# Writing a sixteen-sequence recurrent block as one program: pass boundaries, expert weights, tail slots and input quantisation

## The chip, the cores and the metric

The kernel runs on one core of a Trainium2 chip. The number of this study is the device time of one execution in microseconds (us), from the first to the last instruction of the program with what lies around it. Three executions of the kernel before took 4068.05, 4072.6 and 4076.78 us, so its median is 4072.6 us. A further execution was recorded with the hardware profiler; all rows of the trace are from that one.

## The reference, cut to what matters

Sixteen sequences of 512 tokens with 128 features go through two layers. Each layer adds a product of an attention branch and a gated feed-forward branch to its input. Everything is float32.

```python
x = L0_attn_inputs                                   # 16 x 512 x 128
xn = layernorm(x)
s = L0_attn(xn)      # 16 query heads, 4 key/value heads of 64, RMS norm of q and k, rotary, full softmax
g = silu(L0_moe(xn)) # 16 experts of width 64, 2 of 4 groups, 4 experts a token, and a shared one of 128
x = x + s * g
xn = layernorm(x)
s = L1_attn(xn)      # layernorm, 16 heads of 8 in overlapping windows of 64, blend, projection, layernorm, GELU MLP
g = silu(L1_fp4(xn)) # input and hidden activations rounded blockwise (16 elements) to an FP4 grid, width 352
x = x + s * g
```

The routing of layer 0 gives each token a weight for each of the 16 experts (zero for all but four). Each expert's hidden activations are multiplied by that weight before the down projection. The FP4 rounding of layer 1 takes the largest magnitude of a block of 16, scales by it, rounds to the grid and scales back.

## The kernel before, in words

The tokens of one sequence are four tiles of 128 partitions. The work of the 16 sequences is laid out as 18 **passes**. In the pass of index i three things run side by side on all engines: the *main* part of layer 0 for sequence i-1 (scores, softmax, values, experts, output), the *ahead* part of layer 0 for sequence i (layer norm, projections, RMS norm, rotary, so that its scores can begin with the next pass), and the *second* part, which is all of layer 1 for sequence i-2. The first pass has only the ahead part, the last one only the second part, and the passes next to them lack one part.

Each engine runs a program of its own, and the order in it is written by hand. `one_pass` holds for each engine a generator `layer0` that steps through 54 **slots** n, and a generator `layer1`; `both` interleaves them, two steps of layer 1 for each of the first 32 slots and one for each slot after that. What happens in which slot is a table of numbers at the head of the file:

- Slots 0 to 31 are the score slots. Slot n computes two score tiles of 128x512 (TensorE L989), their row maxima (VectorE L754), exp with row sums (ScalarE L533), in the next slot the transposes of both tiles (L996), copied back half by ScalarE (L541) and half by VectorE (L762), and two slots later the product with the values (L1010). Every fourth slot the reciprocal row sums are spread by GpSimd (L467), transposed (L978) and multiplied in (VectorE L746).
- In slots 8, 14, 16, 22 and 24 VectorE does the routing (L697 to L730).
- In slot 27 VectorE takes the layer-norm statistics of the sequence ahead (L673, L676), in slot 28 it normalises (L681), in slot 30 TensorE transposes it.
- In slot 32 (`TAIL`) TensorE transposes the routing weights, split in two parts `C2` (L1018), and ScalarE copies them to `CTS` (L569).
- Slots 33 to 48 are the tail. Slot 33+p projects tile p of the sequence ahead (L1036), p from 0 to 15. ScalarE squares it (L560) and copies its values (L565); VectorE sums the squares (L772) and does the rotary products and their sum (L777, L779, L782) into one of three buffers `T1`; GpSimd takes the root, as a multiply-add (L442) and a power of -0.5 over 128x5 (L443), and scales the tile (L458, L460); three slots later TensorE transposes it (L1026) and ScalarE copies it into `QKT` (L550).
- Slots 33 to 41 also hold the experts, one chunk c of two experts each and at last the shared one: gate and up products (L1041, L1044), for c below 8 a product of a 0/1 table `SEL` with `CTS` that spreads the two experts' weights over 128 partitions (L1049), SiLU (ScalarE L576), the copy of the spread weights to one of two buffers (ScalarE L582), the product of gate and up (VectorE L794) and the product with the weights (GpSimd L478).
- The down projections (L1058) follow in slots 43 to 46, the output projection of the attention (L1074) in slots 48 to 51, and at the end of slot 53 VectorE forms the layer's result (L803, L805) in `X1`.

Layer 1 starts in slot 0 with the statistics of `X1`. Its windowed attention is 16 pairs, one for each of the slots from 5 on (L1124, L1135, L1150 on TensorE; L856, L859, L870, L871 on VectorE; L614 on ScalarE). Its MLP and gated part follow from slot 25 on. The rounding of its input to FP4 is the generator `quantise` (L257 to L280), of which one step is taken in each of the pairs 1, 3, 4, 9, 11 and 12 (`XQ_AT`). The rounding of the hidden activations uses the same lines in slots 34 to 44.

PSUM has eight banks. Four of them go round among the users of layer 0 in the order in which `Plan` lists them, so each user waits until the fourth user before it has been read (`take`, `freed`).

Passes 0, 1, 16 and 17 are written out; passes 2 to 15 are the body of one hardware loop (`nc.Fori`). Each pass is a block of its own. At its end all engines meet, `clear` sets all semaphores to zero and an all-engine barrier follows. So every wait inside a pass counts from zero.

## Time and profile before

| what | value |
|---|---|
| median of three executions | 4072.6 us (4068.05 to 4076.78) |
| profiled execution, its own time | 4078.93 us |
| its span, first to last instruction | 4076.9 us |
| mean granted TensorE clock | 0.942 of full speed |
| TensorE busy | 3514.8 us (86%), 29577 products |
| VectorE busy | 2812.9 us (69%) |
| ScalarE busy | 2067.0 us (51%) |
| GpSimd busy | 1057.8 us (26%) |
| data moved by DMA | 24.07 MB |

The profile gives busy time, which leaves out waits, branches and semaphore work. Busy time of TensorE is no measure of how fast it works: the same product takes longer at a lower granted clock. Waits are read from the timeline, where a row gives the start, the time taken, the engine, the line and, in brackets, how long the engine had been idle and what released it. One pass of the loop body takes (3473.6 - 286.7) / 13 = 245.1 us by the first and last issue of its input load (L420). The pass that is looked at most closely here begins at 1511 us.

### The profile page before, as it was taken

To read this page: it belongs to the slowest core of one execution; us is meant where nothing else is said; L and a number is where in the kernel's file an instruction comes from. 1 tells how busy PE (TensorE), PEld (TensorE's weight loads), DVE (VectorE), ACT (ScalarE), POOL (GpSimd) and SP (SyncE) were. 2 spreads that over 40 slices of the span, in tenths; PEclk is the share of its full clock that TensorE was granted. 3 is DMA by queue.
4 is the path that set the end of the run, shared out by engine and by line. 5 is a ranking of instruction groups with operands and counts; after the bars stand their busy time and mean duration, and the time that the engine had idled before them with its cause. 6 is when DMAs were issued, how large, how long until landed. Compare 5 with 4: busy or idle time off the path is not lost. (4 is left out here: it accounts for less than half of the span.)

```text
span 4076.9 us, 80234 instructions
## 1 busy us (share of the span) xinstructions
PE 3514.8 (86%) x29577; PEld 2328.5 (57%) x29577; DVE 2812.9 (69%) x6223; ACT 2067.0 (51%) x4689; POOL 1057.8 (26%) x1502
## 2 busy tenths in 40 slices
PE   3989889898898989889898898989889898898976
PEld 1556556565555656566566555656566565556644
DVE  4667666776767767666776767677666776767654
ACT  1555545464554545545455554545545455554532
POOL 4050411505023050410505023050420505024010
PEclk8999989999899999999999899999989999999986
DMA  2000000000000000000000000000000000000000
GB/s 59 6 6 2 1 10 1 9 2 4 7 1 9 2 9 2 1 10 1 9 2 4 7 1 9 2 9 2 1 10 1 9 2 2 8 1 6 1 3 3
DMA packets 32435, 24.07 MB, mean 6 GB/s; under 512 B 4512, under 2 KB 30944, under 8 KB 32000
## 3 DMA queue, kind: packets, MB, share of 16 engines
q1 hardware_dynamic: 32000, 18.33, 1.5%
q8 instruction: 266, 4.36, 0.5%
q14 instruction: 169, 1.38, 0.1%
HBM read 14.13 MB, written 4.19 MB: 4 GB/s over the span
## 5 line engine op out<-in xcount | busy, mean ns | idle before, releaser
L533 ACT ACTIVATE ATT<-PS,NMX 128x512 f32<-128x512 f32 x1024 | 694.0, 683 | 629.7 <-DVE NMX L754 626.7
L754 DVE TENSOR_REDUCE NMX<-PS 128x1 f32<-128x512 f32 x1024 | 653.0, 679 | 380.4 <-PE PS L989 379.8
L989 PE MATMUL PS<-QKT 64*128 64x512 f32 x2048 | 624.6, 690 | 163.6 <-issue 81.0
L996 PEld LDWEIGHTS PS<-ID,ATT 128*128 128x128 f32 x4096 | 458.7, 146 | 499.4 <-issue 471.8
L996 PE MATMUL PS<-ID,ATT 128*128 128x128 f32 x4096 | 599.1, 289 | 75.1 <-ACT CXT L521 72.1
L467 POOL COPY GSIL<-REC 128x512 f32<-128x512 f32 x128 | 78.4, 613 | 2227.3 <-DVE REC L751 2227.3
L1010 PE MATMUL PS<-ATT,VE 128*64 128x128 f32 x8192 | 571.8, 283 | 7.4 <-DVE CXT L746 7.4
L1010 PEld LDWEIGHTS PS<-ATT,VE 128*64 128x64 f32 x8192 | 453.7, 140 | 60.8 <-issue 52.5
L614 ACT ACTIVATE WATT<-WATT 128x512 f32<-128x512 f32 x256 | 161.5, 631 | 526.7 <-DVE WATT L859 400.4
L762 DVE COPY ATT<-PS 128x512 f32<-128x512 f32 x512 | 349.2, 682 | 44.7 <-PE PS L996 43.2
L989 PEld LDWEIGHTS PS<-QKT 64*128 64x128 f32 x2048 | 172.2, 199 | 332.1 <-issue 212.4
L443 POOL TENSOR_TENSOR RS<-RS,HALF 128x5 f32<-128x5 f32 x256 | 317.8, 1242 | 21.3
L541 ACT ACTIVATE ATT<-PS 128x512 f32<-128x512 f32 x512 | 303.7, 594 | 0.0
L856 DVE TENSOR_REDUCE MX<-PS 128x8 f32<-128x512 f32 x192 | 132.7, 691 | 175.8 <-PE PS L1124 172.4
L1036 PE MATMUL PS<-WQKV,XNA 128*128 128x384 f32 x512 | 225.5, 524 | 32.8 <-DVE ATT L782 32.2
L550 ACT ACTIVATE QKT<-PS 128x384 f32<-128x384 f32 x256 | 125.7, 491 | 242.6 <-PE PS L1026 242.6
L772 DVE TENSOR_REDUCE SS<-SQ 128x5 f32<-128x320 f32 x256 | 124.4, 486 | 167.9 <-ACT VE L565 124.6
L1026 PE MATMUL PS<-ID,ATT 128*128 128x128 f32 x768 | 133.9, 285 | 91.0 <-DVE ATT L782 73.1
L460 POOL TENSOR_TENSOR ATT<-ATT,RS 128x320 f32<-128x320 f32 x256 | 203.9, 797 | 20.0
L533 ACT ACTIVATION_READ_ACCUMULATOR ATT<-PS,NMX 128x1 f32 x1024 | 201.0, 196 | 0.0
L1150 PE MATMUL PS<-VB,WATT 128*64 128x18 f32 x4096 | 172.6, 218 | 22.8 <-DVE WATT L859 20.0
L1150 PEld LDWEIGHTS PS<-VB,WATT 128*64 128x64 f32 x4096 | 148.5, 143 | 70.0 <-issue 70.0
(196 smaller groups left out, 5805.2 us busy)
## 6 DMA issues: line engine op xcount, KB each, us to landing
X<-in_x SPq DMA_DIRECT2D x32, 256.0 KB, 3.0
out<-X1B SPq DMA_DIRECT2D x16, 256.0 KB, 2.3
WQKV<-in_wqkv SPq DMA_DIRECT2D x1, 768.0 KB, 4.4
WG<-in_wg_t SPq DMA_DIRECT2D x1, 576.0 KB, 5.9
WU<-in_wu_t SPq DMA_DIRECT2D x1, 576.0 KB, 6.9
WD<-in_wd_t SPq DMA_DIRECT2D x1, 576.0 KB, 8.0
WO<-in_wo_t SPq DMA_DIRECT2D x1, 512.0 KB, 5.2
W<-in_w SPq DMA_DIRECT2D x2, 256.0 KB, 3.3
```

The source lines that it names most:

```text
L443: return pool.tensor_tensor(dst, dst, HALF[:, 0:dst.shape[1]], ALU.pow)
L460: pool.tensor_tensor(qk, qk, wide(RS[:, i, :], DH), ALU.mult)\
L533: act.activation(PR[:, u % NP, :], PS[:, plan.bank("scores", u), :], ACT.Exp, bias=NMX[:, u:u + 1], accum_out=SUM[:, u:u + 1]).then_inc(s. ...
L541: act.activation(PT[:, v % NP, :], PS[:, plan.bank("probs", v), :], ACT.Copy)\
L614: act.activation(PX[:, q % 2, :, :, :], PX[:, q % 2, :, :, :], ACT.Exp)\
L754: dv.tensor_reduce(NMX[:, u:u + 1], PS[:, plan.bank("scores", u), :], AX.X, ALU.max, negate=True).then_inc(s.neg_max, 1)
L762: dv.tensor_copy(PT[:, v % NP, :], PS[:, plan.bank("probs", v), :])\
L989: pe.matmul(PS[:, banks[half], :], QKT[rows, g, j % 2, t * P:(t + 1) * P], QKT[rows, g, 2, :], start=True, stop=True).then_inc(s.s_psum, 1)
L996: last = pe.transpose(PS[:, bank, k * P:(k + 1) * P], PR[:, v % NP, k * P:(k + 1) * P], ID[:, :])
L1010: last = pe.matmul(PS[DH * half:DH * half + DH, BO, t * P:(t + 1) * P], VE[:, g, k, :], PT[:, (2 * i + half) % NP, k * P:(k + 1) * P], sta ...
L1036: pe.matmul(PS[:, bank, 0:GW], XNA[:, t * P:(t + 1) * P], WQKV[:, g, :], start=True, stop=True).then_inc(s.proj_psum, 1)
L1150: last = pe.matmul(PS[WIN * bk:WIN * bk + WIN, BL1[w % 2], at:at + 18], PTS[:, v % 2, r, a2, WIN * bk:WIN * bk + WIN], VB[par][:, 2 * m + ...
```

## The change

It does five things.

1. **One program.** The loop, the blocks, `clear` and the barriers between passes are gone; each engine has one program in which all 18 passes stand one after the other. Semaphores are never cleared; `Plan` carries in `past` how far each had counted, and every wait adds that. Where a barrier had kept order, a wait is added: TensorE waits in slot 2 for the last result (`x1_ready`), since `BO` holds it, and at the head of each group of scores and values for the copies of the pass before; GpSimd waits for `x1_ready` before it first spreads row sums and for `stored` before it copies `X1`; VectorE waits for `logit_exp` before routing. The order of the four PSUM banks goes on from pass to pass.
2. **Expert weights by DMA.** `SEL`, its products and ScalarE's copies are gone. The weights are transposed as plain float32 into `CTS` (16x512) in slot 28 (`WEIGHTS`) instead of 32, stored to DRAM, and SyncE loads each expert's row back to 64 partitions, two DMAs a chunk, into four buffers that lie in `X`, `XN`, `GSIL` and `R2`.
3. **Roots of two tiles at once.** GpSimd takes the roots of tiles p-1 and p together (128x10) in the slots of odd p, and scales tile p-1 in slot 33+p. `T1` has four buffers, and a tile is transposed four slots after its projection (`TURN`).
4. **Input quantised later.** The six steps of `quantise` for the input of layer 1 are taken behind the normalisation of `R2`, one in that step of layer 1 and one in each of the next five, with other scratch tiles.
5. **Loads.** SyncE loads the next `X` once the experts of the pass before have used it.

```diff
-NORM, XTURN = 27, 30
+NORM, XTURN, WEIGHTS = 27, 30, 28
-TURN = {n + 3: p for n, p in PROJ.items()}
+TURN = {n + 4: p for n, p in PROJ.items()}
...
+        rope = (4 * (GH + 1) + GH) * DH
+        EXPD = [t[:, :, :].rearrange("p t h -> p (t h)") for t in (X, XN, GSIL, R2)]
...
-        def clear():
-            nc.sync.sem_clear(range(body_sems[0].num, body_sems[-1].num + 1))
-            nc.all_engine_barrier(sem_only=True)
...
 # SyncE
+                for plan in passes:
+                    past = plan.past
+                    if plan.ahead:
+                        if plan.index >= 1:
+                            sp.wait_ge(s.ln_done, past.ln_done)
+                        if plan.index >= 2:
+                            sp.wait_ge(s.h_ready, past.h_ready)
+                        sp.dma_start(X[:, :, :], x[plan.nxt, :, :].rearrange("(t p) h -> p t h", p=P))\
...
+                        sp.wait_ge(s.comb_t, past.comb_t + 1)
+                        sp.dma_start(weights, CTS[:, :]).then_inc(s.comb_stored, 16)
+                        sp.wait_ge(s.comb_stored, past.comb_stored + 16)
+                        for c in range(NCH):
+                            i = c % 4
+                            if c == 0 and plan.ahead:
+                                sp.wait_ge(s.ln_done, past.ln_done + 1)
+                            elif c == 1 and plan.ahead:
+                                sp.wait_ge(s.xt_psum, past.xt_psum + 1)
+                            elif c == 2:
+                                sp.wait_ge(s.sums_psum, past.sums_psum + H // 2)
+                            elif c == 3 and plan.second:
+                                sp.wait_ge(s.s1_ready, past.s1_ready + 1)
+                            elif c >= 4:
+                                sp.wait_ge(s.h_ready, past.h_ready + c - 3)
+                            for e in range(2):
+                                sp.dma_start(EXPD[i][IM * e:IM * e + IM, :], weights[2 * c + e].partition_broadcast(IM))\
+                                    .then_inc(SPREAD[i], 16)
...
 # GpSimd
-                                pool.wait_ge(s.sumsq, p + 1)
-                                rstd(RS[:, i, :], SS[:, i, :], 1.0 / DH, 1e-6).then_inc(s.rstd_qk, 1)
+                        p = plan.proj.get(n, 0)
+                        if p % 2 == 1:
+                            pool.wait_ge(s.sumsq, past.sumsq + p + 1)
+                            two = slice((p - 1) % 4, (p - 1) % 4 + 2)
+                            rstd(RS[:, two, :].rearrange("p i h -> p (i h)"),
+                                 SS[:, two, :].rearrange("p i h -> p (i h)"),
+                                 1.0 / DH, 1e-6).then_inc(s.rstd_qk, 1)
+                        if n - 1 in plan.proj:
+                            p = plan.proj[n - 1]
...
-                                pool.wait_ge(s.weights_copied, c + 1)
-                                pool.tensor_tensor(HC[c], HH[:, c % 2, :], EXPD[c % 2], ALU.mult)\
+                            pool.wait_ge(SPREAD[c % 4], past.spread + 32 * (c // 4 + 1))
+                            pool.tensor_tensor(HC[c], HH[:, c % 2, :], EXPD[c % 4], ALU.mult)\
...
 # ScalarE
-                                    act.activation(EXPD[c % 2], PS[:, plan.bank("expand", c), :], ACT.Copy)\
-                                        .then_inc(s.weights_copied, 1)
...
 # VectorE
-                            if q in XQ_AT and next(xq, OVER) == OVER:
-                                dv.sem_inc(s.xq_ready, 1)
...
                         normed(1, R2, XL).then_inc(s.ln_done1, 1)
+                    xq = quantise(dv, ch, XN1[:, :, :], QB, QA, XS)
+                    next(xq)
                         for _ in range(5):
                             yield
+                        if next(xq, OVER) == OVER:
+                            dv.sem_inc(s.xq_ready, 1)
...
 # TensorE
+                            if i == 0 and plan.index >= 2:
+                                pe.wait_ge(s.x1_ready, past.x1_ready)
...
-                                    pe.matmul(PS[:, bank, :], SEL[:, c, :], CTS[:, :], start=True, stop=True)\
-                                        .then_inc(s.expand_psum, 1)
...
-        one_pass(None, None, 0)
-        one_pass(0, None, 1)
-        with nc.Fori(1, B - 1) as b:
-            one_pass(b, b - 1, b + 1)
-        one_pass(B - 1, B - 2, None)
-        one_pass(None, B - 1, None)
+                for plan in passes:
+                    both(layer0(plan) if plan.main or plan.ahead else None, layer1(plan) if plan.second else None)
```

What this does to the order of instructions is seen best at three places. The first is VectorE from the end of one pass to the start of the next, before:

```order
L803 TENSOR_TENSOR GSIL<-GSIL,PS 128x512
L805 TENSOR_TENSOR X<-X,GSIL 128x512
L408 UNCONDITIONAL_BRANCH
L1230 REGISTER_ALU
L1230 COMPARE_AND_BRANCH
L667 UNCONDITIONAL_BRANCH
L673 BN_STATS ST<-X 128x6 x4
L676 BN_AGGR MV<-ST 128x2 x4
L754 TENSOR_REDUCE NMX<-PS 128x1 x2
```

and with the change:

```order
L839 TENSOR_TENSOR GSIL<-GSIL,PS 128x512
L841 TENSOR_TENSOR X<-X,GSIL 128x512
L708 BN_STATS ST<-X 128x6 x4
L711 BN_AGGR MV<-ST 128x2 x4
L788 TENSOR_REDUCE NMX<-PS 128x1 x2
```

The same arithmetic stands there without the branches, and without the barrier that stood between them. The second place is GpSimd in the tail, two tiles before:

```order
L442 TENSOR_SCALAR RS<-SS 128x5
L443 TENSOR_TENSOR RS<-RS,HALF 128x5
L458 TENSOR_TENSOR ATT<-ATT,RS 128x64
L460 TENSOR_TENSOR ATT<-ATT,RS 128x320
L478 TENSOR_TENSOR ATT<-WATT,GSIL 128x512
L442 TENSOR_SCALAR RS<-SS 128x5
L443 TENSOR_TENSOR RS<-RS,HALF 128x5
L458 TENSOR_TENSOR ATT<-ATT,RS 128x64
L460 TENSOR_TENSOR ATT<-ATT,RS 128x320
L478 TENSOR_TENSOR ATT<-WATT,R 128x512
```

and with the change:

```order
L466 TENSOR_SCALAR RS<-SS 128x10
L467 TENSOR_TENSOR RS<-RS,HALF 128x10
L488 TENSOR_TENSOR ATT<-ATT,RS 128x64
L490 TENSOR_TENSOR ATT<-ATT,RS 128x320
L510 TENSOR_TENSOR ATT<-WATT,XN 128x512
L488 TENSOR_TENSOR ATT<-ATT,RS 128x64
L490 TENSOR_TENSOR ATT<-ATT,RS 128x320
L510 TENSOR_TENSOR ATT<-WATT,GSIL 128x512
```

One pair of root instructions of twice the width stands for two pairs. The third place is VectorE behind the normalisation of `R2` (slot 25), with the change:

```order
L716 TENSOR_SCALAR XL<-R,MV,RSTD 128x128 x4
L282 TENSOR_REDUCE FH<-XN 128x4x8
L286 TENSOR_SCALAR FH<-FH 128x4x8
L287 RECIPROCAL FH<-FH 128x4x8
L288 TENSOR_SCALAR FH<-FH 128x4x8
L291 TENSOR_TENSOR KP<-XN,FH 128x4x128
L780 TENSOR_TENSOR CXT<-CXT,PS 128x512
L788 TENSOR_REDUCE NMX<-PS 128x1 x2
L796 COPY ATT<-PS 128x512
L296 TENSOR_SCALAR WATT<-KP 128x4x128
L298 TENSOR_SCALAR WATT<-WATT 128x4x128
L302 TENSOR_TENSOR KP<-KP,WATT 128x4x128
```

Before, the normalisation (L681 there) was followed at once by the product L746 and the maxima L754 of the next slot; the six steps stood in slots 6 to 17. The rest of them (one L302, and L305) now stands behind the maxima of slot 27.

## Rows read from the trace of the kernel before

**Rows 1.** The page: busy time of each engine.
```profile
PE 3514.8 (86%) x29577; PEld 2328.5 (57%) x29577; DVE 2812.9 (69%) x6223; ACT 2067.0 (51%) x4689; POOL 1057.8 (26%) x1502
```

**Rows 2.** Busy time by stage: the first pass's tail, then four stages of one pass.
```profile
core 0: us, PE busy (x) PEld busy (x) DVE busy (x) ACT busy (x) POOL busy (x), PEclk, DMA share, GB/s
59.80:102.90 43.10, 26.80 (x79) 14.04 (x78) 26.54 (x61) 15.07 (x43) 37.12 (x62) 0.66 0.00 1
1542.00:1621.80 79.80, 72.46 (x821) 48.24 (x822) 64.90 (x153) 46.83 (x109) 1.84 (x3) 0.98 0.01 2
1640.00:1662.00 22.00, 21.05 (x161) 13.66 (x160) 12.22 (x37) 13.31 (x26) 3.69 (x5) 1.00 0.00 1
1688.40:1725.50 37.10, 28.92 (x87) 13.34 (x86) 33.39 (x62) 19.76 (x44) 32.54 (x43) 1.00 0.00 1
1725.50:1752.00 26.50, 26.42 (x215) 24.51 (x213) 18.11 (x35) 11.37 (x28) 20.42 (x31) 1.00 0.04 11
```

**Rows 3.** Timeline where the loop goes back.
```profile
1506.35 1.95 PE L1074 MATMUL PS<-WO,CXT 128*128 128x128 f32 x16
1509.11 0.69 DVE L805 TENSOR_TENSOR X<-X,GSIL 128x512 f32<-128x512 f32 x1
1513.71 0.87 DVE L673 BATCH_NORM_STATS2 ST<-X 128x6 f32<-128x128 f32 x4 [3.91 <-issue]
1514.56 3.59 PE L989 MATMUL PS<-QKT 64*128 64x512 f32 x8 [6.26 <-issue]
1514.62 0.38 DVE L676 BATCH_NORM_AGGREGATE MV<-ST 128x2 f32<-128x6 f32 x4
1516.66 1.29 DVE L754 TENSOR_REDUCE NMX<-PS 128x1 f32<-128x512 f32 x2 [1.67 <-PE PS L989]
1522.50 2.08 PE L989 MATMUL PS<-QKT 64*128 64x512 f32 x4 [2.89 <-ACT ATT L533]
```

**Rows 4.** Timeline at a pass boundary outside the loop.
```profile
3713.90 0.69 DVE L805 TENSOR_TENSOR X<-X,GSIL 128x512 f32<-128x512 f32 x1
3715.51 0.87 DVE L673 BATCH_NORM_STATS2 ST<-X 128x6 f32<-128x128 f32 x4 [0.92 <-PEq L380]
```

**Rows 5.** Granted clock in short stretches behind the loop's boundary.
```profile
1524.00:1526.00 2.00, 2.00 (x9) 1.49 (x8) 1.29 (x2) 0.70 (x3) 0.00 (x0) 0.50 0.00 0
1564.00:1568.00 4.00, 3.99 (x48) 3.09 (x48) 1.86 (x4) 2.26 (x6) 0.00 (x0) 0.70 0.00 0
```

**Rows 6.** GpSimd's groups, shapes kept apart: count, busy us, mean ns.
```profile
L443 POOL TENSOR_TENSOR RS<-RS,HALF 128x5 f32<-128x5 f32 x256 | 317.8, 1242 | 21.3
L443 POOL TENSOR_TENSOR RSTD<-RSTD,HALF 128x4 f32<-128x4 f32 x64 | 64.8, 1012 | 5.3
L442 POOL TENSOR_SCALAR RS<-SS 128x5 f32<-128x5 f32 x256 | 64.4, 251 | 117.2 <-DVE SS L772 99.6
```

**Rows 7.** Timeline of the tail slots.
```profile
1708.90 0.48 DVE L772 TENSOR_REDUCE SS<-SQ 128x5 f32<-128x320 f32 x1 [0.59 <-DVE KP L266]
1714.15 1.14 DVE L782 TENSOR_TENSOR ATT<-ATT 128x320 f32<-128x320 f32 x1
1715.44 0.52 PE L1026 MATMUL PS<-ID,ATT 128*128 128x128 f32 x3 [1.14 <-DVE ATT L782]
```

**Rows 8.** Timeline of the score slots with input quantisation, and of slots 26 to 28.
```profile
1558.34 0.68 DVE L266 TENSOR_TENSOR R<-XN,XL 128x512 f32<-128x512 f32 x1
1564.01 0.63 PE L996 MATMUL PS<-ID,ATT 128*128 128x128 f32 x4 [2.10 <-ACT CXT L521]
1654.61 1.29 DVE L754 TENSOR_REDUCE NMX<-PS 128x1 f32<-128x512 f32 x2 [3.85 <-PE PS L989]
1660.43 0.69 DVE L892 TENSOR_TENSOR RES<-PS,R 128x512 f32<-128x512 f32 x1 [3.94 <-PE PS L1188]
```

**Rows 9.** DMA issues: count, KB each, us to landing.
```profile
X<-in_x SPq DMA_DIRECT2D x32, 256.0 KB, 3.0
WD<-in_wd_t SPq DMA_DIRECT2D x1, 576.0 KB, 8.0
```

More of the change, by code:

```diff
@@ L131, in bank, with plans @@
[L131 to L132 removed]
+                uses.append((self.index, "proj", self.proj[n]))
+            if self.main and n in MOE:
+                uses += [(self.index, "gate", MOE[n]), (self.index, "up", MOE[n])]
+            if self.ahead and n == LOGIT:
+                uses.append((self.index, "logits", 0))
+    def bank(self, kind, i):
+        return BR[self.uses.index((self.index, kind, i)) % len(BR)]
+def plans():
+    past = {name: 0 for counts in (MAIN, AHEAD, SECOND) for name in counts}
+    uses, some = [], lambda b: b if 0 <= b < B else None
+    return [Plan(i, past, uses, some(i - 1), some(i), some(i - 2)) for i in range(B + 2)]
@@ new lines, in layer1 @@
+                    ch.link(dv.scalar_tensor_tensor(fo, fo, 0.5, S1[:, :, :].rearrange("p t h -> p (t h)"),
+                                                    ALU.mult, ALU.mult))
+                    dv.tensor_tensor(OUT[:, :, :], X1B[:, :, :], fo.rearrange("p (t h) -> p t h", t=NT), ALU.add)\
+                        .then_inc(s.out_ready, 1)
+                    yield
+                for plan in passes:
+                    both(layer0(plan) if plan.main or plan.ahead else None, layer1(plan) if plan.second else None)
@@ new lines, in layer1 @@
+                    yield
+                    pe.wait_ge(s.fht_ready, past.fht_ready + 3)
+                    for t in range(NT):
+                        for c, (a, n) in enumerate(FCH):
+                            last = pe.matmul(PS[:, b0_, t * P:(t + 1) * P], FHT[0:n, c, t * P:(t + 1) * P],
+                                             WFD[0:n, c, :], start=(c == 0), stop=(c == 2))
+                    last.then_inc(s.fd_psum, 1)
+                    yield
+                for plan in passes:
+                    both(layer0(plan) if plan.main or plan.ahead else None, layer1(plan) if plan.second else None)
```

1596 lines of the change are left out of this document (789 added, 807 removed).

## Prediction

> **What bounds the kernel now.** I read the page first, then busy time by stage, then the timeline of one pass from boundary to boundary. The page says TensorE is busy 86% and VectorE 69% of the span [rows 1], and neither number says what ends a stage. The stages do [rows 2]. In the score slots that carry a pair of layer 1, TensorE is busy 72.5 of 79.8 us: it is nearly the bound, and what it idles is waits for a late VectorE or ScalarE. In slots 25 to 28 it is busy 21.1 of 22.0 us, and VectorE has room (12.2 us). In the nine slots with experts it is otherwise: TensorE 28.9 of 37.1 us, VectorE 33.4 and GpSimd 32.5. Those slots belong to VectorE and GpSimd. In the rest of the tail TensorE is the bound again (26.4 of 26.5 us). Between passes nobody works: TensorE ends its last product at 1506.35 + 1.95 = 1508.30, and the first row maxima of the next pass start at 1516.66 [rows 3].
>
> All sums are made against the profiled execution, 4078.9 us (span 4076.9, so 2.0 us lie around it). It is 6.3 us above the median of 4072.6; I take that off at the end. A change under 0.2% (8 us) could not be told from none.
>
> **The change, part by part.**
>
> *Boundaries.* VectorE adds the last result from 1509.11 to 1509.80. Then come block end, barrier, semaphore clear and jump back, and the statistics of layer 1 start at 1513.71, after 3.91 us that the trace calls issue [rows 3]. Statistics and aggregate end at 1514.62 + 0.38 = 1515.00, and the maxima could begin, but TensorE, which restarted at 1514.56, delivers only at 1516.66. With the change TensorE goes on to the scores at 1508.3, without waiting for the result (that wait stands in slot 2), and they are done while VectorE still adds. So VectorE alone sets the time: 1509.80 + 0.05 (its link wait) + 1.29 (statistics to end of aggregate) gives maxima at 1511.15 instead of 1516.66, 5.5 us sooner. The loop goes back 13 times: 71 us. At the boundaries outside the loop the gap between the two VectorE rows is only 3715.51 - 3714.59 = 0.92 us [rows 4]; there are four, worth about 0.8 each: 3 us. Together **74 us**. Both ends: the four cheap ones bound a boundary from below (0.8), the whole stretch 1508.30 to 1516.66 from above (8.4); I take 5.5 because VectorE's own chain is unchanged and stands in the rows.
>
> The difference between 3.91 us in the loop and 0.92 outside is the jump. The Trainium skill (Runtime: NRT & Kernel Launch, Instruction fetch mechanics) says that instructions are fetched ahead strictly in sequence and that a taken branch to a page outside the window stalls until it is fetched; the trace agrees, with 3.0 us more where the loop goes back.
>
> What is late next: TensorE still waits in slot 1 for exps, since in slots 0 and 1 VectorE does two layer norms beside the maxima. It now waits 2.89 us there, and the clock is at half speed (0.50, the 1.2 GHz level) around 1524 to 1526 [rows 3, 5]. I let this stay.
>
> *Expert slots.* Removed per chunk: one product of TensorE and one copy of ScalarE, neither of which is the bound here; cost nothing, gain nothing directly. But the expanded weights were the fifth user of four banks a slot. In the old rotation the transposes of the next slot inherited the bank of the projection and waited for the rotary sum (1.14 us of idle TensorE in the row shown), and the next projection stood behind them [rows 7]. With four users a slot, the transposes have a bank of their own, and the projection starts directly at the end of the rotary sum. That takes about 0.35 us (three transposes) out of the chain L782, L1026, L1036, L560, L565, L772, which left VectorE idle 0.59 us in the slot shown. Six slots idle like that: 2.1 us. GpSimd: a power over 128x5 takes 1.24 us on average, over 128x4 1.01 [rows 6]. A width of 10 lies between 1.24 (width free) and 2.48 (two of them); the slope of 0.16 to 0.23 us a column puts it near 2.1. With one L442 of 0.25 saved per two tiles GpSimd gains (2 x 1.49 - 2.35) / 2 = 0.31 us a tile, about 2.8 us over nine slots. That removes part of the overlap in which VectorE's rows are stretched (L782 1.14 us where 0.49 is usual [rows 7]; four such rows in this stretch, 2.6 us together): I take 1.1. Sum 3.2 us a pass, in 15 passes **48 us**. Ends: 0 (VectorE stays the bound with all of its work) and 5.8 (all of its idle time and most stretching gone) a pass, so 0 to 87 us. In the first pass the tail is GpSimd's alone (37.1 busy of 43.1 us [rows 2]): 16 tiles by 0.31 gives **5 us**.
>
> The rule of the Trainium skill that speaks against this (SBUF — State Buffer, Who interferes with whom) is that GpSimd and VectorE share a port pair under an exclusive lock, held for a whole instruction, and that a VectorE instruction with two SBUF inputs is caught by it. That is a rival below.
>
> *New waits of the DMA path.* For chunks 4 to 7 SyncE waits for the product of chunk c-4, then issues two loads; they are needed four slots later, some 4 x 3.9 = 15.6 us. The input load of 256 KB lands in 3.0 us, the slowest large load, among a crowd, in 8.0 [rows 9]. Hidden, with 7 us to spare even then. Chunks 0 and 1 are issued before slot 31, chunks 2 and 3 at slot 33, with two slots (8 us) to go. The store and the wait for it stand behind slot 28. The output store queues behind chunk 7, which is issued before slot 41; harmless. Transposing the weights in slot 28 as plain float32 costs TensorE some 0.2 us more than in slot 32: **-2 us** in all.
>
> *Input quantisation.* The six steps are 5.0 us of VectorE a pass (the row shown is one of four of 0.68 us [rows 8]). They leave slots where TensorE waits for VectorE or for ScalarE behind it. At 1564.01 TensorE had idled 2.10 us, and the steps L266 and the routing stood ahead of what was late; then the clock fell (0.70 over the next 4 us [rows 5], costing 1.6 us in the products there). The other steps have smaller waits behind them. I count 0.3 + 0.7 + 0.7 + 0.7 us for the steps in slots 6, 8, 14 and 16, nothing for 9 and 17, where VectorE waited for TensorE, and a third of the clock's price: 2.9 us a pass, 15 passes, **44 us**. Where they go, VectorE idles 3.85 us ahead of the maxima of slot 27 and 3.94 ahead of L892 [rows 8], both behind TensorE; 5 us fit. Ends: 0 and 5.0 + 1.6 = 6.6 a pass, 0 to 99 us. The last pass has layer 1 alone, where pairs are a plain chain with VectorE in it: **3 us**.
>
> Sum: 74 + 48 + 5 - 2 + 44 + 3 + 1 (fewer setup copies) = 173. 4078.9 - 173 - 6.3 = 3899.6; **3900 us**.
>
> **The rivals.**
>
> *TensorE stays warm.* If the shorter gap also keeps the clock up in slots 1 to 3, the 6 us that it works there at half speed [rows 5] shrink by 3, and slot 9's dip goes fully (1 us): 4 us a pass in 13 passes, 3848 us. For it: the cold start at 1514.56 (eight products in 3.59 us) surely goes. Against: the wait of 2.89 us stays, and a wait of 2.10 was enough for a fall at 1564 [rows 5, 8].
>
> *Only the barriers pay.* The longer power holds VectorE's rotary sum longer; the row stretched to 1.14 us beside a power of up to 1.5 would be stretched by 0.85 more beside one of 2.35, in every second tile, and eats the 3.2 us of the expert slots; the quantisation only moves waits. By the lock rule named above this is what would happen. Then 4078.9 - 74 - 9 - 6.3 = 3990 us. For it: VectorE is busy 90% there whatever happens. Against: GpSimd holds the port for less time in all, and the idle 0.59 us is no matter of ports.
>
> *The loads are late, and it is slower.* The weights of each chunk make a round through SyncE and DRAM. It decides once the time from product c-4 to landing passes 15.6 us. Two times four chunks hang on it one behind the other, so to lose more than the 173 us the sum gains, 11.6 us a pass, the round must take 27 us; at 30 us it is 4078.9 - 6.3 - 173 + 15 x 14.4 = 4116 us. For it: 16 loads a pass, each 64 times the same 2 KB row, whose like the trace has only in the crowded setup. Against: 8.0 us is the slowest landing in the trace.
>
> *The change does little*, because TensorE's 3515 busy us hide it: within 8 us of 4073. The boundary rows speak plainly against it.
>
> **How the numbers follow.** Forecast 0.60, warm clock 0.20, barriers only 0.14, late loads 0.03, no difference 0.02, and 0.01 slower in some other way. The forecast's own spread, by the ends of its two wide terms, is some 50 us to either side. The range reaches down through the warm case and up most of the way to barriers only: 3825 to 3980. Faster 0.94, same 0.02, slower 0.04.
>
> **What would show it.** Right: pass boundaries where TensorE's scores follow the output projection within 0.5 us and maxima start about 2.9 us after it; a pass of about 233 us instead of 245.1; nine expert slots in 34 us; the power over 128x10 near 2.1 us; weights landed before GpSimd asks, so no wait of L510 for a DMA; VectorE's waits ahead of slot 27's maxima and of the sum behind the MLP (3.85 and 3.94 us) shrunk, TensorE still at 95% there. Wrong: GpSimd waiting for DMA, the rotary sum stretched beyond 1.5 us, new idle time of TensorE in slots 26 to 28, or a fetch stall in the straight program.

## The result, and the profile after

The changed kernel takes 3931.2 us (median of 4 executions, 3928.35 to 3931.56), the kernel before 4070.3 us beside it: a ratio of 0.9658, 95% interval 0.9639 to 0.9677. The forecast was 3900 with a range of 3825 to 3980. The profiled spans are 4076.9 and 3929.1 us, 147.8 apart, at mean granted clocks of 0.942 and 0.962.

The page of the changed kernel: the busy row, which answers to [rows 1], and two kinds of DMA issue, with count, KB each and us to landing, beside [rows 9].

```profile
PE 3401.4 (87%) x29449; PEld 2281.7 (58%) x29449; DVE 2842.7 (72%) x6189; ACT 1990.4 (51%) x4561; POOL 985.5 (25%) x1246
...
X<-in_x SPq DMA_DIRECT2D x32, 256.0 KB, 2.9
X<-weights SPq DMA_DIRECT2D x64, 128.0 KB, 2.9
```

TensorE is busy 113 us less. The 128 products that are gone, those with `SEL`, had 63 us of this in the kernel before:

```profile
L1049 PE MATMUL PS<-CTS,SEL 32*128 32x512 f32 x128 | 63.2, 494 | 0.0
```

The other 50 us go with the higher clock. The spread of the weights lands in 2.9 us, and no load of it comes late, as GpSimd's rows will show. DMA moves 57.3 MB instead of 24.1.

Busy time by stage in the changed kernel, to be read against [rows 2]: the first pass's tail (from its first to past its last sum of squares), the same fifteen score slots with pairs, slots 25 to 28, and the nine expert slots.

```profile
core 0: us, PE busy (x) PEld busy (x) DVE busy (x) ACT busy (x) POOL busy (x), PEclk, DMA share, GB/s
57.21:96.00 38.79, 25.50 (x80) 14.11 (x78) 29.27 (x64) 15.03 (x44) 33.14 (x44) 0.74 0.00 1
1479.23:1555.57 76.34, 70.83 (x821) 47.29 (x822) 60.25 (x143) 46.86 (x109) 1.85 (x3) 1.00 0.01 2
1573.78:1597.34 23.56, 21.13 (x161) 13.66 (x160) 17.64 (x47) 13.30 (x26) 3.69 (x5) 1.00 0.00 1
1623.50:1659.40 35.90, 27.39 (x78) 12.79 (x77) 33.98 (x61) 14.81 (x35) 28.91 (x31) 0.95 0.13 39
```

The 821 products of those score slots, which took 79.8 us, take 76.3: TensorE is busy 70.8 us instead of 72.5, at a clock of 1.00, and idles 5.5 instead of 7.3. The 161 products of slots 25 to 28 take 23.6 us instead of 22.0. TensorE is busy as long there as before, so these 1.56 us are new waits. In the expert slots VectorE is busy 34.0 of 35.9 us, 95%. In the first tail the two windows begin at different places; from the first to the last sum of squares it is 33.9 us instead of 39.2.

GpSimd's groups, shapes kept apart (count, busy us, mean ns, idle before them and its releasers), against [rows 6]:

```profile
L467 POOL TENSOR_TENSOR RS<-RS,HALF 128x10 f32<-128x10 f32 x128 | 256.8, 2006 | 10.7
L467 POOL TENSOR_TENSOR RSTD<-RSTD,HALF 128x4 f32<-128x4 f32 x64 | 64.8, 1012 | 5.3
L510 POOL TENSOR_TENSOR ATT<-WATT,X 128x512 f32<-128x512 f32 x32 | 49.9, 1559 | 119.9 <-DVE WATT L830 119.9
```

The power over 128x10 takes 2.01 us. GpSimd's product with the weights in `X` waits 119.9 us in all, those with the other three buffers 5.3 together, all of it for VectorE and none for a DMA.

The boundary between two passes on VectorE's and TensorE's timeline (start, us, idle before and releaser), against [rows 3]:

```profile
1448.88 1.95 PE L1115 MATMUL PS<-WO,CXT 128*128 128x128 f32 x16
...
1451.09 1.99 PE L1030 MATMUL PS<-QKT 64*128 64x512 f32 x8
1451.65 0.69 DVE L841 TENSOR_TENSOR X<-X,GSIL 128x512 f32<-128x512 f32 x1
1452.48 0.87 DVE L708 BATCH_NORM_STATS2 ST<-X 128x6 f32<-128x128 f32 x4
1453.39 0.38 DVE L711 BATCH_NORM_AGGREGATE MV<-ST 128x2 f32<-128x6 f32 x4
1453.69 1.26 DVE L788 TENSOR_REDUCE NMX<-PS 128x1 f32<-128x512 f32 x2
1455.30 1.30 PE L1037 MATMUL PS<-ID,ATT 128*128 128x128 f32 x8 [2.23 <-ACT ATT L572]
...
1460.08 2.08 PE L1030 MATMUL PS<-QKT 64*128 64x512 f32 x4 [3.48 <-ACT ATT L572]
```

The scores start 0.26 us behind the output projection and take 1.99 us where they took 3.59; from the last add to the maxima it is 2.04 us instead of 7.55. TensorE then idles 2.23 and 3.48 us, and its clock falls all the same, as the windows of slots 1 to 3 show, against [rows 5]:

```profile
1458.00:1460.00 2.00, 0.00 (x0) 0.00 (x0) 2.00 (x4) 1.51 (x5) 1.89 (x3) 0.57 0.40 116
1460.00:1462.00 2.00, 1.92 (x4) 0.53 (x4) 1.40 (x4) 0.42 (x1) 0.55 (x1) 0.50 0.00 0
```

To place the rest of the gain I took the start of each slot's maxima, and of each sum of squares in the tail, from VectorE's timeline, for passes 4 to 15, and averaged the slots' lengths. A pass is 9.7 us shorter:

| part of a pass | before to after, us |
|---|---|
| slot 0 (the boundary) | -5.49 |
| slots 1 and 3 | +0.28 |
| slots 2 and 4 to 25 | -4.69 |
| slot 26 | +1.56 |
| nine expert slots and the step into them | -1.87 |
| rest of the tail | +0.50 |

Of the 147.8 us, 12.3 lie before the first result (285.06 to 272.80 us), 135.3 between first and last result, 0.3 behind it.

### The profile page after: what moved, and what is told of

It reads as the page before. It is cut to its first block, busy times and chain, and to the rows that moved or that the text cites. A ratio compares the mean times of both kernels' runs of the same rounds, so it can differ in the third digit from the quotient of the medians.

```text
span 3929.1 us, 79077 instructions
## 1 busy us (share of the span) xinstructions
PE 3401.4 (87%) x29449; PEld 2281.7 (58%) x29449; DVE 2842.7 (72%) x6189; ACT 1990.4 (51%) x4561; POOL 985.5 (25%) x1246
## 4 chain that ended last, share of the span: by engine, by line
PE 51%; DVE 30%; issue 10%; ACT 6%; POOL 2%; DVEq 0%; DMA 0%; POOLq 0%; ACTq 0%
PE PS L1030 9%; PE PS L1055 8%; PE PS L1037 8%; DVE NMX L788 4%; PE PS L1192 3%; PE PS L1166 3%; PE PS L1115 3%; DVE WATT L895 2%; ACT ATT L572 2%; PE PS L1080 2%; PE PS L1177 2%; DVE ATT L811 2%; DVE MX L892 2%; DVE ATT L813 2%; PE PS L1230 2%
## 5 line engine op out<-in xcount | busy, mean ns | idle before, releaser
L1037 PEld LDWEIGHTS PS<-ID,ATT 128*128 128x128 f32 x4096 | 449.4, 144 | 495.9 <-issue 444.8
L1037 PE MATMUL PS<-ID,ATT 128*128 128x128 f32 x4096 | 588.0, 285 | 88.8 <-ACT CXT L557 54.4
L1030 PE MATMUL PS<-QKT 64*128 64x512 f32 x2048 | 589.7, 654 | 84.8 <-ACT ATT L572 78.8
L1055 PE MATMUL PS<-ATT,VE 128*64 128x128 f32 x8192 | 557.8, 278 | 7.5 <-DVE CXT L780 7.5
L1055 PEld LDWEIGHTS PS<-ATT,VE 128*64 128x64 f32 x8192 | 441.9, 138 | 60.7 <-issue 57.1
L1030 PEld LDWEIGHTS PS<-QKT 64*128 64x128 f32 x2048 | 162.9, 189 | 240.1 <-issue 119.4
L467 POOL TENSOR_TENSOR RS<-RS,HALF 128x10 f32<-128x10 f32 x128 | 256.8, 2006 | 10.7
L599 ACT ACTIVATE SQ<-PS 128x320 f32<-128x320 f32 x256 | 112.0, 437 | 185.7 <-PE PS L1080 185.1
L1087 PE MATMUL PS<-XNT,WG 128*128 128x512 f32 x288 | 161.7, 645 | 39.4 <-DVE ATT L816 37.6
L895 DVE TENSOR_TENSOR WATT<-PS,MX 128x512 f32<-128x512 f32 x256 | 177.0, 691 | 8.7
```

Source lines behind the costliest of these rows:

```text
L467: return pool.tensor_tensor(dst, dst, HALF[:, 0:dst.shape[1]], ALU.pow)
L895: last = dv.tensor_tensor(PX[:, i, :, :, :], sc, wide(mx, WIN), ALU.subtract)
L1030: pe.matmul(PS[:, banks[half], :], QKT[rows, g, j % 2, t * P:(t + 1) * P], QKT[rows, g, 2, :], start=True, stop=True).then_inc(s.s_psum, 1)
L1037: last = pe.transpose(PS[:, bank, k * P:(k + 1) * P], PR[:, v % NP, k * P:(k + 1) * P], ID[:, :])
L1055: last = pe.matmul(PS[DH * half:DH * half + DH, BO, t * P:(t + 1) * P], VE[:, g, k, :], PT[:, (2 * i + half) % NP, k * P:(k + 1) * P], sta ...
```

## The experiments

All times are medians beside the kernel before on the same chip. Its own executions spread over 11 to 22 us in each group, those of the changed kernel over 3, so kernels made from the changed one are compared with 3931.2 us, and single slots with its slots. The changed kernel was not run again beside them. Slot n stands for the time from the maxima of slot n-1 to those of slot n.

### Undoing the parts one by one

**The quantisation back between the pairs.**

```diff
+XQ_AT = (1, 3, 4, 9, 11, 12)
...
-                    xq = quantise(dv, ch, XN1[:, :, :], QB, QA, XS)
-                    next(xq)
...
+                        if q in XQ_AT and next(xq, OVER) == OVER:
+                            dv.sem_inc(s.xq_ready, 1)
```

> The changed kernel with one part undone: the quantisation of the input goes back between the pairs of heads (1, 3, 4, 9, 11, 12), with the scratch tiles it had there. The pass of the changed kernel is 235.5 us and shows slots 7, 10, 11, 15, 17 and their like shorter by 5.2 us in all and slot 26 longer by 1.56 us. Theory (the move pays by the VectorE time that it takes out of the pairs, less what it costs behind slot 26): +3.6 us in each of 15 passes, +54 us, near 3985 us; the forecast's own figure was 2.9, +44 us. Rival (the pairs were shortened by the other parts and the move only carried waits elsewhere): 0 to +15 us, at most 3946 us.

Measured: 3978.9 us (ratio 0.9766, 0.9749 to 0.9784), +47.8: 6 short of the theory's 54, and not the rival. The slots say more (passes 4 to 15). Slot 26 gets its 1.56 us back; slots 4 to 25 lose 5.15 us, and slot 3 gains 0.19. Of the 5.15, slots 10 and 11 together lose 3.16, and that is not VectorE's work. Windows of this kernel between the maxima of slots 9, 10 and 11, first in the pass at 273.67 us, then in the one at 1705.46:

```profile
323.03:329.13 6.10, 5.22 (x62) 3.77 (x63) 4.62 (x9) 3.61 (x9) 0.00 (x0) 1.00 0.00 0
329.13:333.55 4.42, 4.42 (x57) 2.94 (x55) 3.63 (x8) 2.95 (x8) 0.00 (x0) 1.00 0.01 4
```

```profile
1754.07:1761.92 7.85, 6.96 (x53) 4.23 (x54) 4.63 (x10) 3.62 (x9) 0.00 (x0) 0.62 0.00 1
1761.92:1767.76 5.84, 5.84 (x64) 4.36 (x65) 3.73 (x9) 2.95 (x8) 0.00 (x0) 0.92 0.01 3
```

It is the same work, and VectorE and ScalarE are busy as long. At a granted clock of 1.00 the two slots take 10.52 us; with a stretch at the lower level (0.62 and 0.92 on average) they take 13.69. In the kernel before, the 15 passes with these slots show 10.52 once, 12.09 once, 13.7 twelve times and 15.20 once. In the changed kernel all fifteen show 10.5. So of 5.15 us a pass, 2.0 are VectorE's work that stood ahead of TensorE's, and 3.2 are the clock that fell behind it. Between the kernel before and the changed one slots 10 and 11 gained 2.8.

**Single roots.**

```diff
-                        if p % 2 == 1:
+                        if n in plan.proj:
...
-                            two = slice((p - 1) % 4, (p - 1) % 4 + 2)
+                            rstd(RS[:, p % 4, :], SS[:, p % 4, :], 1.0 / DH, 1e-6).then_inc(s.rstd_qk, 1)
```

> The changed kernel with one part undone: GpSimd takes the root of each tile by itself (two powers over 128x5 in place of one over 128x10); everything else stays. In the changed kernel one power over 128x10 takes 2.0 us and one over 128x5 took 1.2 us in the kernel before, eight more of them in a pass. Theory (in the expert slots VectorE's own work is the bound, 34.0 of 35.9 us busy, and GpSimd follows): +0.5 to 1 us a pass, and 5 to 7 us more in the first pass, where no expert work lies beside it: +13 to +20 us, near 3948 us. Rival (GpSimd's roots hold the projection of Q, K and V back, as the forecast had it): 2.8 us a pass and the first pass, near +48 us, 3979 us.

Measured: 3931.8 us (0.9649, 0.9632 to 0.9667), +0.6. Both were wrong on the sum. The trace shows two effects that cancel. The first result comes 5.8 us later: 4.1 in the first pass's tail, the rest in the tail of the next pass, which has no layer 1 beside it. Later passes are 0.2 to 0.3 us shorter on average, 4.9 us in all. VectorE's busy time in the nine slots is nearly the same as with two-tile roots (33.9 us in the pass shown, 33.8 on average, for 34.0), though distributed otherwise:

```profile
2333.65:2369.31 35.66, 25.68 (x76) 12.15 (x75) 33.90 (x61) 14.53 (x35) 31.16 (x42) 1.00 0.13 38
```

The clock is 1.00 here, and 0.95 in the changed kernel's expert slots. With single roots, four of the passes 2 to 15 have 1.00 there and take 35.66 us, the other ten have 0.95 and take 36.0 to 36.4. So about half a microsecond of this stage goes with a short clock fall in it. The kernel before has it too, in all of these passes but the one of [rows 2], whose nine slots take 37.1 us where the others take 37.5 to 37.8.

**The old rotation of the banks.** `Plan` lists a dummy user in the place of the spread weights, whose turn is skipped.

```diff
+                if MOE[n] < NCH:
+                    uses.append((self.index, "none", MOE[n]))
```

> The changed kernel with the rotation of the PSUM banks in the nine expert slots as it was before, when the transpose of the weights took a turn of its own: one turn is skipped in each slot, with no instruction added, so that a projection takes its bank back from a different user. Theory of the forecast (the chain through the banks gave 2.1 us a pass): +2.1 us in each of 15 passes, +31 us, near 3962 us. Rival (VectorE's own 34.0 us of work bound these slots before and after, and the banks never did): 0, within 4 us of 3931.

Measured: 3954.7 us (0.9707, 0.9689 to 0.9724), +23.5: with the forecast's mechanism, three quarters of its size, and against the rival. TensorE's groups in the nine expert slots of one pass (busy us, mean ns, idle before them and what ended it), here with the old rotation, 2343.41 to 2381.46:

```profile
L1085 PE MATMUL PS<-WQKV,XNA 128*128 128x384 f32 x20 | 9.2, 543 | 4.1 <-DVE ATT L818 4.1
L1075 PE MATMUL PS<-ID,ATT 128*128 128x128 f32 x21 | 3.9, 300 | 6.9 <-DVE ATT L818 6.9
```

and in the changed kernel, 2330.03 to 2365.93:

```profile
L1087 PE MATMUL PS<-XNT,WG 128*128 128x512 f32 x17 | 9.8, 658 | 2.8 <-DVE ATT L816 2.7
L1080 PE MATMUL PS<-WQKV,XNA 128*128 128x384 f32 x20 | 8.6, 512 | 5.7 <-DVE ATT L816 5.7
L1070 PE MATMUL PS<-ID,ATT 128*128 128x128 f32 x21 | 3.6, 280 | 0.0
```

With the old rotation the transposes wait 6.9 us for the rotary sum, with the projection queued behind them. In the changed kernel they don't wait at all. VectorE's idle time in the stage goes from 1.9 to 4.1 us. On average the nine slots are 2.1 us longer, the forecast's figure, and the rest of the tail is 0.4 shorter, so that a pass loses 1.7.

**Barriers put back, without a loop**, and **the loop written out, with its barriers**, take a boundary apart:

```diff
+        for group in [[p] for p in passes]:
+            with nc.Block() as block:
```

> The changed kernel with a barrier of all engines put back between sequences, each pass in a block of its own, but no loop: no jump back and no clearing of semaphores. Before, the last add to the first maximum took 7.2 to 7.8 us over a loop-back, 2.8 to 3.5 us over a boundary outside the loop, and 2.0 us in the changed kernel. Theory (barrier and jump are two costs, the barrier the smaller one): 17 boundaries at 0.8 to 1.4 us, +13 to +24 us, near 3950 us. Rival (the barrier is the whole 5.5 us): +74 to +90 us, near 4013 us.

```diff
-        with nc.Fori(1, B - 1) as b:
-            one_pass(b, b - 1, b + 1)
+        for b in range(1, B - 1):
+            one_pass(b, b - 1, b + 1)
```

> The kernel before with its hardware loop written out: the same blocks, barriers and clearing of semaphores between sequences, but no jump back. Theory (the jump and the fetch behind it are the larger part of the 5.5 us that a loop-back costs more than none; the boundaries outside the loop cost 0.8 to 1.4): 13 boundaries at 3 to 4.5 us, -40 to -58 us, near 4021 us. Rival (the barriers and the clearing are the cost): 0 to -10 us.

Measured: 3934.6 us (0.9655, 0.9638 to 0.9673), +3.4, for the barriers alone, under even the theory's 13. And 4023.0 us (0.9876, 0.9855 to 0.9897), -45.8, for the loop written out, within the theory's range. In the slots a barrier costs 0.36 us at the boundary, and doing away with the jump gives 4.54. Barrier and clearing together, as the written-out loop has them, leave slot 0 at 11.09 us where the changed kernel has 10.13: 0.96 us. No run has the clearing alone. The Trainium skill (Runtime: NRT & Kernel Launch, Instruction fetch mechanics) says that a taken branch to a page outside the fetched ones stalls until that page is there. The 4.54 us agree with it, but no row shows the fetch itself, and what the loop did with registers went with the jump. Of the 4.54 only 3.4 stay: without the jump the clock falls further in slots 10 and 11. They take 15.2 us in eleven of fifteen passes there, instead of 13.7.

**The quantisation moved in the kernel before, and nothing else.**

> The kernel before with one part of the change alone: the quantisation of the input moved behind the score tiles, barriers, loop, the transposed weights and the single roots as they were. The pass before is 245.6 us. Theory (the move is worth 3.6 us a pass by itself: 5.2 us out of the pairs, 1.56 us back in slot 26): 15 passes, -54 us, near 4016 us. Rival (it pays only together with the other parts): 0 to -15 us.

Measured: 4033.9 us (0.9909, 0.9890 to 0.9929), -34.9. By the slots it gives 3.1 us a pass, and the profiled spans differ by 47.6; the medians' 35 is less, since the profiled execution of before is at the upper end of its 18 us. By the medians it is midway between theory and rival, by the slots (47 us in 15 passes) nearer the theory. Slots 10 and 11 take 10.5 us in all passes: the move alone keeps the clock up, so the part pays without the others.

### Where the rest of the expert slots' gain is

> The changed kernel with GpSimd's product of the expert activations with the routing weights done for 8 of 512 columns only; so the weighting of the experts by the router is left out for nearly all tokens. GpSimd then touches memory for some 29 us less in the expert slots of a pass. Theory (VectorE's instructions stretch while GpSimd works, 302's from 878 to 1122 ns, and that is why the slots lost only 1.4 us): the nine slots shorten by 2 to 3 us a pass, -30 to -45 us, near 3893 us. Rival (VectorE's stretch does not come from that product, or TensorE bounds the slots as soon as VectorE is faster): 0 to -8 us.

```diff
-                            pool.tensor_tensor(HC[c], HH[:, c % 2, :], EXPD[c % 4], ALU.mult)\
+                            pool.tensor_tensor(HC[c][:, 0:8], HH[:, c % 2, 0:8], EXPD[c % 4][:, 0:8], ALU.mult)\
```

Measured: 3883.9 us (0.9540, 0.9521 to 0.9559), -47.3, 2.9 us a pass: a little beyond the lock theory's 30 to 45. GpSimd's busy time in the nine slots fell by 9 us, from 28.95 to 20.00, not by the 29 of the expectation. A window of the nine expert slots of one pass and two groups of VectorE in it:

```profile
2304.64:2338.05 33.41, 25.68 (x76) 12.16 (x75) 31.64 (x62) 14.54 (x35) 20.00 (x32) 1.00 0.12 41
...
L816 DVE TENSOR_TENSOR ATT<-ATT 128x320 f32<-128x320 f32 x9 | 5.4, 595 | 0.3
...
L302 DVE TENSOR_TENSOR KP<-KP,WATT 128x704 f32<-128x704 f32 x2 | 1.8, 880 | 0.0
```

In the changed kernel (2330.03 to 2365.93) the same groups:

```profile
2330.03:2365.93 35.90, 27.39 (x78) 12.79 (x77) 33.99 (x61) 14.80 (x35) 28.95 (x31) 0.95 0.12 39
...
L816 DVE TENSOR_TENSOR ATT<-ATT 128x320 f32<-128x320 f32 x9 | 6.0, 670 | 0.3
...
L302 DVE TENSOR_TENSOR KP<-KP,WATT 128x704 f32<-128x704 f32 x2 | 2.2, 1122 | 0.0
```

VectorE's busy time fell by 2.35 us and the stage by 2.49, but the clock is 1.00 in this pass and 0.95 in the other. A pass of this kernel at 0.95 takes 33.88 us with 31.73 of VectorE: 2.0 us less time for 2.3 us less work. So nearly each microsecond of stretch is a microsecond of time. VectorE's rows with two inputs in SBUF are longer where GpSimd's product is whole. The rule of the Trainium skill (SBUF — State Buffer, Who interferes with whom) says that such instructions contend with a GpSimd instruction that reads SBUF, and that a `tensor_scalar` in a two-port mode contends with GpSimd too. The trace agrees for the first. The next fence has a `tensor_scalar`, L286, that takes 0.76 us beside a product of GpSimd; no row tells its mode.

### Slot 26

In the changed kernel the stretch of slot 26 on VectorE, and TensorE behind it:

```profile
1579.57 0.68 DVE L282 TENSOR_REDUCE FH<-XN 128x32 f32<-128x512 f32 x1
1580.29 0.76 DVE L286 TENSOR_SCALAR FH<-FH 128x32 f32<-128x32 f32 x1
1581.08 0.35 DVE L287 RECIPROCAL FH<-FH 128x32 f32<-128x32 f32 x1
1581.47 0.18 DVE L288 TENSOR_SCALAR FH<-FH 128x32 f32<-128x32 f32 x1
1581.69 0.69 DVE L291 TENSOR_TENSOR KP<-XN,FH 128x512 f32<-128x512 f32 x1
1582.41 0.69 DVE L780 TENSOR_TENSOR CXT<-CXT,PS 128x512 f32<-128x512 f32 x1
1583.02 1.28 DVE L788 TENSOR_REDUCE NMX<-PS 128x1 f32<-128x512 f32 x2
...
1587.73 1.12 PE L1221 MATMUL PS<-HT,W 128*128 128x512 f32 x2 [1.48 <-ACT QP L670]
```

2.8 us of quantisation stand ahead of the maxima; ScalarE's exp and then its activation for the MLP come late, and TensorE idles 1.48 us. The trial hands the same steps out later:

```diff
-                    next(xq)
-                    for _ in range(5):
+                    for steps in (0, 2, 1, 2, 1):
                         yield
-                        if next(xq, OVER) == OVER:
-                            dv.sem_inc(s.xq_ready, 1)
+                        for _ in range(steps):
+                            if next(xq, OVER) == OVER:
+                                dv.sem_inc(s.xq_ready, 1)
```

> The changed kernel with the five steps of the moved quantisation handed out later: none before the maxima of slot 26, then two, one, two and one. In the changed kernel slot 26 takes 1.56 us longer than before, because its maxima stand behind two steps on VectorE, and TensorE then idles 1.5 and 2.2 us. Theory (that queue is the whole of it): -1.5 us in each of 15 passes, -23 us, near 3908 us. Rival (the work only moves and slots 27 and 28, or the transpose of the quantised input, wait for it instead): within 5 us of 3931, or slower.

Measured: 3906.6 us (0.9596, 0.9580 to 0.9612), -24.6. Slot 26 is back at 4.71 us and slots 27 to 31 are unchanged: the theory's 23 within 2 us.

### Toward a better version

**Two-tile roots in the first pass alone**, with later quantisation:

```diff
+                            k = 1 if plan.main else 2
```

> The changed kernel with the later quantisation (3906.6 us) and, with it, roots of two tiles in the first pass alone and of one tile in all others. With single roots everywhere the first add came 5.8 us later and each pass was 0.24 us shorter. Theory (the two-tile root pays where GpSimd alone sets the time, 5.8 us once, and costs a little where VectorE does): -3 to -4 us, near 3903 us. Rival (the 0.24 us belongs to the place of the other work and goes with the later quantisation): 0, 3906.6.

Measured: 3903.0 us (0.9593, 0.9578 to 0.9607), -3.7, as the theory has it, though by another sum: a pass is 0.46 us shorter on the average of all fifteen, and the first result comes 2.8 us later, since the second pass has single roots here.

**The maxima ahead of layer 1's norms** at the start of a pass: `yield` goes ahead of `stats(1, X1)` on VectorE, and one behind the third norm is dropped.

> The changed kernel with one order changed on VectorE at the start of a pass: the maxima of slots 0, 1 and 2 stand ahead of layer 1's statistics and norms, not behind them. TensorE idles 2.2 and 3.5 us there now and works at 0.50 of its clock from 1460 to 1464. Theory (what is left of the gap between passes is VectorE's order and the clock that falls behind it): maxima 1.3, 2.6 and 3 us sooner, clock back sooner, 2 to 3.5 us a pass, -30 to -52 us, near 3890 us. Rival (layer 1's chain of norms is the path through slots 2 to 4, and only moves the wait there): within 8 us of 3931, or slower.

Measured: 3929.8 us (0.9659, 0.9644 to 0.9674), -1.4: the rival. The maxima of slots 0 and 1 come 1.2 and 2.9 us sooner, and slot 3 takes 3.1 more. TensorE's timeline in a usual pass of this kernel:

```profile
1689.77 2.08 PE L1030 MATMUL PS<-QKT 64*128 64x512 f32 x4 [1.74 <-ACT ATT L572]
1691.77 1.97 PE L1037 MATMUL PS<-ID,ATT 128*128 128x128 f32 x8
1695.55 1.11 PE L967 MATMUL PS<-ID,XL 128*128 128x128 f32 x4 [1.81 <-DVE XL L716]
1696.59 1.97 PE L1055 MATMUL PS<-ATT,VE 128*64 128x128 f32 x16
```

What the maxima won, TensorE waits ahead of layer 1's transposes, with its clock at 0.50. In one pass (at 1450.78) the clock was back at 1.00 by 1460; the same four products took 0.66 instead of 1.11 us, and the pass 233.5 instead of 235.5.

**All three.**

> The changed kernel with all three: later quantisation, mixed roots, maxima first. If the three places are independent, it stands below 3931.2 by 24.6 + 3.5 and by whatever the maxima alone give (theory 30 to 52): 3851 to 3873 us. Rival (they meet in one stage, or the clock falls in another place for it): no better than the sum of the first two, near 3903 us.

Measured: 3895.0 us (0.9572, 0.9559 to 0.9585), 8.0 below the first two together: neither. In this kernel about half of the passes have the clock back in time (slot 3 at 8.4 us, the others 9.7 to 10.9), which gives the maxima a small gain.

**Layer 1's projections half a slot later**, on top of that: on TensorE and ScalarE layer 1 starts after six steps instead of five, VectorE's part follows, and the idle step ahead of the pairs is dropped.

> The changed kernel with later quantisation, mixed roots and maxima first (3895.0 us), and with layer 1's transposes and projections half a slot later on every engine that takes part, so that TensorE has the product with the values and the scores of slot 3 ahead of them and not behind them. With the maxima first alone TensorE idled 1.81 us ahead of layer 1's transposes, and in most passes the clock stood at 0.50 for some 9 us from there on; slot 3 took 8.4 to 10.1 us. Theory (what the earlier maxima won was lost in that wait and in the clock): slot 3 near 6 us, some 1.5 to 2.5 us a pass in 15 passes, 3857 to 3873 us. Rival (layer 1's chain is the path through slots 3 to 5 whatever stands ahead of it, since its idle half slot is gone): 3890 us or more.

Measured: 3884.8 us (0.9534, 0.9515 to 0.9554), -10.2. It is between the two. Slot 3 falls to 5.2 us, below what the theory wanted (-3.7 on average). But slots 4 and 5 take 2.9 more: the work has moved there, and TensorE waits 1.09 us for layer 1's keys ahead of the first pair:

```profile
1689.14 0.66 PE L1165 MATMUL PS<-KP,QP 32*64 32x256 f32 x8 [1.09 <-ACT KP L641]
```

This is the fastest version that computes all: 46.4 us under the changed kernel.

## Why the prediction was right, and where its terms were off

**The whole.** 173 us were forecast against the profiled execution and 147.8 came; the forecast of 3900 is 31 below the median. The sign and most mechanisms held, and the boundaries are the largest part; the expert slots, second in the forecast, came third. Of the 25 us that are missing the expert slots alone make 28; the other terms nearly balance. A pass takes 235.5 us where 233 was named, and the expert slots 35.9 where 34. Per part:

| term | forecast | measured |
|---|---|---|
| boundaries | 74 | about 70: 5.2 us a pass in the slots, 13 times, and a little outside |
| input quantisation | 44 | 47.8 undone alone; 34.9 done alone |
| expert slots | 48 | about 20 (1.4 us a pass) |
| setup and the tails of the first two passes | 6 | 12.3 |
| last pass | 3 | 0.3 |
| transposes of the weights | -2 | not visible in slot 28 |

**Boundaries: right.** VectorE's chain alone now sets the time. The maxima start 2.86 us behind the output projection, where 2.9 was named. The split was right in kind (jump dear, barrier cheap); the 0.8 us that I took for a boundary outside the loop, with barrier and clearing, is 0.96, and the barrier alone 0.36 of it.

**Expert slots: the term that failed.** It had two parts. The banks' chain, put at 2.1 us a pass, is worth 2.1 in these slots and 1.7 in the pass. The other, 1.1 us less stretching since "GpSimd gains", didn't come. GpSimd did gain: it is busy 28.9 us in these slots where it was 33.0. But VectorE is busy 34.0 us where it was 33.1 in a like pass of before, 0.9 more. Its idle time fell from 4.4 to 1.9 us, and the stage by 1.6: the sum of the two. The step that failed is that less time of GpSimd's roots means less overlap with VectorE. Its size was misread as well: in the expert slots of the pass read there, two rotary sums take 1.14 us and two others 0.62 and 0.81, which is 1.7 us above 0.49, and not 2.6. And no row gave the lower slope of 0.16 us a column; from 5 to 10 columns it came out at 0.15.

Which rows are caught can be read. VectorE's rotary sum, the product and the integer step of the rounding, in the nine slots of a like pass of before (1932.70 to 1970.18):

```profile
L782 DVE TENSOR_TENSOR ATT<-ATT 128x320 f32<-128x320 f32 x9 | 5.4, 599 | 0.3
L277 DVE TENSOR_TENSOR KP<-KP,WATT 128x704 f32<-128x704 f32 x2 | 1.8, 877 | 0.0
L271 DVE TENSOR_SCALAR WATT<-KP 128x704 int32<-128x704 int32 x2 | 1.0, 516 | 0.0
```

The integer step in the changed kernel, beside its L816 of 670 ns and L302 of 1122 ns above; then the three with single roots (2333.65 to 2369.31):

```profile
L296 DVE TENSOR_SCALAR WATT<-KP 128x704 int32<-128x704 int32 x2 | 1.5, 760 | 0.0
...
L813 DVE TENSOR_TENSOR ATT<-ATT 128x320 f32<-128x320 f32 x9 | 6.8, 759 | 0.3
L302 DVE TENSOR_TENSOR KP<-KP,WATT 128x704 f32<-128x704 f32 x2 | 1.8, 878 | 0.0
L296 DVE TENSOR_SCALAR WATT<-KP 128x704 int32<-128x704 int32 x2 | 1.0, 513 | 0.0
```

With double roots each of the three takes some 0.5 us more than before, and other rows some 0.5 less together. With single roots the rounding is free again and the rotary sum longer still. So the roots' width changes which rows are caught and hardly their sum; why the sum stays is open. That the stretches matter is shown: without GpSimd's product the stage lost 2.0 to 2.5 us. The lock rival was thus half right: stretching took away part of this term, not all of it, and not by the longer power. The longest rotary sum is 1.17 us beside double roots, 1.14 in the kernel before and 1.38 beside single ones.

**Quantisation: right in sum by luck.** Three terms were off and cancelled. VectorE's own share was put at 2.4 us a pass and is 2.0. The clock's was put at a third of 1.6 and is 2.8 to 3.2. I had read its price from the pass at 1509 us, whose slots 10 and 11 take 12.09 us; twelve of fifteen passes take 13.7. And "5 us fit" in slots 25 to 28 was wrong in one place: they fit in VectorE's idle time, but the first two steps stood ahead of slot 26's maxima, which was put at nothing and costs 1.56 us a pass. I had named new TensorE idle time there as a sign of being wrong; it came, with 21.1 of 23.6 us busy. VectorE's idle time ahead of slot 27's maxima is 2.20 us where it was 3.85, and ahead of the sum behind the MLP 2.62 where it was 3.94 [rows 8]: the work did fill idle time there, as said. The later quantisation shows that this cost was in the order, not in the move.

**Start.** The power was put at 2.1 us and takes 2.01. The roots give 4.1 us in the first tail, near the 5. I had forgotten that the next pass has no layer 1 in its tail either: roots and banks give about 2 us each there.

**Last pass.** 3 us forecast, 0.3 measured. Perhaps the plain chain there holds the same VectorE work wherever it stands; this was not tried.

**Warm clock.** I gave it 0.20. Slots 1 to 3 stayed cold, since TensorE still idles 2.2 and 3.5 us there, as argued against it. The part of that rival on the clock's fall behind slot 9 came fully: 2.8 us a pass, where it and the forecast together had 1.6.

**Late loads.** Nothing of it: GpSimd never waits for one.

## What to carry to other kernels

Price a clock fall from all repetitions of a stage, not from one: lay the same slot of every pass side by side, and lengths that come in steps for identical work were the clock here. Of work taken off the engine that TensorE waits for only a part is worth time (2.0 of 5.0 us a pass here), but where the clock fell behind it, that comes on top (3.2 us); where the work goes, look at what stands next on that engine's queue, not at how much idle time the stage has. Undo each part alone: here one part was worth nothing in sum (undone, +5.8 us at the start and -4.9 over the later passes), and a version with each part only where it pays is faster.

## What the runs showed of the hardware

- Two slots of identical work took 10.52, 12.1, 13.7 or 15.2 us, in steps of some 1.6 us, with TensorE's clock at 1.00 or partly at 0.50. Taking 4.5 us out of an earlier place moved most passes from 13.7 to 15.2.
- A loop-back of all engines cost 4.5 us in its slot, a barrier between blocks in straight code 0.36 us, and barrier and clearing of semaphores together 0.96 us.
- With a clock fall of some 3 us in the nine expert slots (mean 0.95 instead of 1.00) they took about 0.5 us more, of some 36.
- GpSimd's power took 1.01 us over 128x4, 1.24 over 128x5 and 2.01 over 128x10.
- A row of 2 KB spread over 64 partitions by DMA landed in 2.9 us, as did a plain load of 256 KB.
- VectorE's small `tensor_scalar` over 128x32, 0.18 us by itself, took 0.76 beside a GpSimd `tensor_tensor` over 128x512.
